# Four stacked attention layers on one core: VectorE takes the first attention's maxima off its scores, raw x goes into them, and the residual stays transposed up to the fourth attention

### What is the reference?

```python
# layer 0: RMS norm, attention with 16 heads of 64, residual
normed = x * rsqrt(mean(x**2) + 1e-6) * norm_w
scores = (normed @ wq) . (ctx @ wk)              # per head
x1 = x + (softmax(scores) @ (ctx @ wv)) @ wo
# layer 1: causal attention with 16 heads of 8, residual, layer norm, gelu MLP
att = softmax(causal(q1 . k1) / sqrt(8)) @ v1
y1 = layernorm(att + x1, ln_g, ln_b)
x2 = gelu(y1 @ W1.T + b1) @ W2.T + b2 + y1
# layer 2: attention with one head, residual
x3 = softmax((x2 @ Wq.T + bq) . (ctx @ Wk.T + bk)) @ (ctx @ Wv.T + bv) + x2
# layer 3: masked attention with 16 heads of 8, output weights, two layer norms, relu MLP
a = softmax(mask(q3 . k3) / sqrt(128)) @ v3 @ w_out + b_out
y3 = layernorm(a + x3, g1, beta1)
out = layernorm(relu(y3 @ w_ff1 + b_ff1) @ w_ff2 + b_ff2 + y3, g2, beta2)
```

### Which lines change?

The scores of layer 0 are made of x itself, transposed as it was loaded; 1/rms is now the scale of the exponential. VectorE subtracts each tile's maxima while it moves the scores from PSUM to SBUF, and the exponential works in SBUF. The output of layer 0, the down product of layer 1 and the output of layer 2 are made transposed, with the operands of each product swapped, and are added to a transposed residual. Layer 1's layer norm still needs rows, so its stage `at1` also transposes `xT["1"]` into a region `x1`; layer 3 adds `qT["3"]` back in rows by a product with the identity in `w3`. The probabilities of layer 2 are divided by their sums before they are transposed. GpSimd no longer makes layer 1's bias (`norm1`) and `x3_bias`. All lists of stages are new.

```diff
 ORDER["loop"]
-        "tensor": ("fold_k_1 y1T_1 h1_0 h1_1 xnT_1 s0_0 f1_0 max0_0 x2T_0 sub0_0 s2_0 s0_1 f1_1 max0_1 p2T_0 x2T_1 sub0_1 s2_1 "
-                   "fold_v_0 fold_v_1 p2T_1 p0T_0 o2_0 o2_1 ctx1 q3T_0 p0T_1 q3T_1 s3_0 o0_0 s3_1 max3_0 o0_1 st3_0 x1T_0 max3_1 "
...
+        "tensor": ("fold_k_1 y1T_1 xnT_1 h1_0 s0_0 f1_0 s0_1 s2_0 h1_1 fold_v_1 fold_v_0 p2T_0 f1_1 ctx1 o2_0 s2_1 p0T_0 p2T_1 "
+                   "s3_0 o0_0 o2_1 p0T_1 max3_0 s3_1 o0_1 st3_0 max3_1 q1_0 st3_1 pv3_0 s1_0 pv3_1 q1_1 at3_0 at3_1 s1_1 a3T_0 "
...
+        "vector": ("stats4- y1T_0 fold_k_0 fold_k_1 y1T_1 squares xnT_1 s0_00 s0_01 f1_0 s0_10 s2_0 s0_11 rsum2_0 sums0_0 f1_1 "
...
 VectorE
-                def maxima0(g):
-                    region_max(("s0", g, 0), "1", g, 0)
-                    link(region_max(("s0", g, 1), "1", g, 1)[0])
-                    max_split("0", "1", g, "p (t s a) -> p t s a")
+                def less_max0(g, t):
+                    ins, free = region_max(("s0", g, t), "0", g, t)
+                    link(ins)
+                    ps, _, _ = opened(("s0", g, t))
+                    dve.tensor_tensor(out=prob[:, g, t, :].rearrange("p (h k) -> p h k", k=KL),
+                                      in0=ps[:, :].rearrange("p (h k) -> p h k", k=KL),
+                                      in1=nmax["0"][:, g, t * HEADS:(t + 1) * HEADS].unsqueeze(2).broadcast_to([P, HEADS, KL]),
+                                      op=ALU.add).then_inc(free, 1)
-                def input_over_rms():
...
 output0
-                    dve.tensor_tensor(out=x1[:, g, :, :], in0=tiles_of(ps), in1=x_in[:, g, :, :], op=ALU.add).then_inc(free, 1)
+                    dve.tensor_tensor(out=xT["1"][:, g, :], in0=ps[:, 0:QL], in1=xT0[:, g, :], op=ALU.add).then_inc(free, 1)
+                def x2_T(g):
...
+                    dve.tensor_tensor(out=xT["3"][:, g, :], in0=ps[:, 0:QL], in1=y_bias["1"][:, g, :], op=ALU.add).then_inc(free, 1)
+                def normalise2(g):
...
+                    link(dve.reciprocal(rsum2[:, g, :], sums2[:, g, :]))
+                    dve.tensor_tensor(out=prob2[:, g, :, :], in0=prob2[:, g, :, :],
+                                      in1=rsum2[:, g, :].unsqueeze(2).broadcast_to([P, TILES, KL]), op=ALU.mult).then_inc(prob2_ready, 1)
 ScalarE
+                def input_T(g):
+                    act.wait_ge(x_split, turn * G + g + 1)
+                    drain(("xnT", g, 0), xT0[:, g, :], lambda ps: ps[:, 0:QL])
-                        b = burst("sub0", g, t)
-                        act.activation(prob[:, g, t, :], psum[b.region][:, :], ACT.Exp).then_inc(drained[b.region], 1)
+                    act.activation(prob[:, g, t, :], prob[:, g, t, :], ACT.Exp,
+                                   scale=rs[:, turn % 2, g * TILES + t:g * TILES + t + 1]).then_inc(exps_ready, 1)
+                def y_bias1(g):
+                    act.activation(y_bias["1"][:, g, :], psum[b.region][:, 0:QL], ACT.Identity, bias=col("b2c"),
+                                   scale=col("ln_gc")).then_inc(drained[b.region], 1)
 TensorE
-                def less_max0(g):
-                    ready(("max0", g, 0))
-                    for t in TS:
-                        b = burst("sub0", g, t)
-                        for c in range(0, HEADS, 8):
-                            last = mm(psum[b.region][:, c * KL:(c + 8) * KL], nmaxT["1"][:, g, t * P:(t + 1) * P], spread[:, c:c + 8, :],
-                                      start=False, stop=True, skip_group_check=True)
 output0
-                    for t in TS:
-                        for c in range(PAIRS):
-                            last = mm(ps[:, t * D:(t + 1) * D], probT["1"][:, g, c, t * P:(t + 1) * P], fold_v[:, g, c, :],
-                                      start=(c == 0), stop=(c == PAIRS - 1))
+                    for c in range(PAIRS):
+                        last = mm(ps[:, 0:QL], fold_v[:, g, c, :], probT["1"][:, g, c, :], start=(c == 0), stop=(c == PAIRS - 1))
+                def attention1(g):
+                    attention("1", g)
+                    transpose_tiles(("x1", g, 0), lambda t: xT["1"][:, g, t * P:(t + 1) * P])
+                def down_T(g):
+                    ready(("h1", g, 0))
+                    ps, full = open_(("f1", g, 0))
+                    for c in range(CHUNKS_FF):
+                        last = mm(ps[:, 0:QL], w2T[:, c, :], hT[:, g, c, :], start=(c == 0), stop=(c == CHUNKS_FF - 1))
+                def out3(g):
...
+                        mm(ps[:, t * D:(t + 1) * D], qT["3"][:, g, rows_of], ident[:, :], start=True, stop=False)
+                        last = mm(ps[:, t * D:(t + 1) * D], xT["3"][:, g, rows_of], w_out[:, :], start=False, stop=True)
-                    pe.wait_ge(xn_ready, turn * G + g + 1)
-                    transpose_tiles(("xnT", g, 0), lambda t: xn[:, g, t, :])
+                    pe.wait_ge(x_loaded, 16 * (turn + 1))
+                    transpose_tiles(("xnT", g, 0), lambda t: x_in[:, g, t, :])
```

More of the change, by code:

```diff
@@ L77 @@
     **each("xnT", "small"), **each("fold_v", "big"),
-    **each_tiles("s0", "big"), **each("max0", "small"), **each_tiles("sub0", "more s0"), **each_tiles("p0T", "big"),
-    **each("o0", "small"), **each("x1T", "small"), **each("q1", "small"), **both_halves("s1", "big"),
-    **each("max1", "small"), **both_halves("st1", "big"), **each("pv1", "small"), **each("at1", "small"),
+    **each_tiles("s0", "big"), **each_tiles("p0T", "big"),
+    **each("o0", "small"), **each("q1", "small"), **both_halves("s1", "big"),
+    **each("max1", "small"), **both_halves("st1", "big"), **each("pv1", "small"), **{"at1_%d" % g: [("at1", g, 0, "small"), ("x1", g, 0, "small")] for g in SEQS},
     "ctx3": [("ctx_k3", 0, 0, "small"), ("ctx_v3", 0, 0, "small")],
@@ L83 @@
 BACK = {
-    **each("y1T", "small"), **each("h1", "big"), **each("f1", "small"), **each("x2T", "small"), **each("s2", "small"),
-    **each("p2T", "small"), **each("o2", "big"), **each("q3T", "small"), **both_halves("s3", "big"), **each("max3", "small"),
+    **each("y1T", "small"), **each("h1", "big"), **each("f1", "small"), **each("s2", "small"),
+    **each("p2T", "small"), **each("o2", "big"), **both_halves("s3", "big"), **each("max3", "small"),
     **both_halves("st3", "big"), **each("pv3", "small"), **each("at3", "small"), **each("a3T", "small"), **each("w3", "small"),
@@ L133 @@
 ROOMY = {
-    "first": ("at1_0 at1_1 ctx3 l3_full o0_0 o0_1 pv1_0 q1_0 x1T_0").split(),
-    "loop": ("at3_1 ctx3 f3_0 max0_1 max3_0 pv1_1 pv3_1 q3T_0 xnT_0 y3T_1").split(),
-    "last": ("a3T_0 f1_0 f1_1 f3_0 p2T_1 pv3_1 s2_0 w3_0 w3_1 x2T_1 y1T_1 y3T_0 y3T_1").split(),
-}
-FRONT_ITEMS = {*FRONT, *WEIGHTS, "squares", "bias_sums", "xn", "sums0_0", "sums0_1", "mask", "key_blocks1", "key_blocks3",
-               "stats1", "norm1", "st1_00", "st1_01", "st1_10", "st1_11"}
+    "first": ("at1_0 ctx3 ctxT l3_full pv1_0 pv1_1 q1_0").split(),
+    "loop": ("at3_0 ctxT f1_0 f1_1 f3_0 f3_1 o0_1 pv1_0 pv1_1 q1_1 s2_1 xnT_0 y3T_0 y3T_1").split(),
+    "last": ("a3T_1 at3_1 f1_0 f1_1 f3_0 p2T_0 p2T_1 pv3_0 pv3_1 s2_1 y1T_1 y3T_1").split(),
+}
+FRONT_ITEMS = {*FRONT, *WEIGHTS, "xT_0", "xT_1", "squares", "bias_sums", "xn", "sums0_0", "sums0_1", "mask", "key_blocks1", "key_blocks3",
+               "stats1", "norm1", "s0_00", "s0_01", "s0_10", "s0_11", "exp0_00", "exp0_01", "exp0_10", "exp0_11",
+               "st1_00", "st1_01", "st1_10", "st1_11"}
 def passes():
@@ L309, in build @@
         xT = {l: sb("xT" + l, [P, G, QL]) for l in "13"}
[L310 to L313, removed]
+        x_hi, x_lo = (sb(n, [P, G, QL], f32r) for n in ("x_hi", "x_lo"))
+        xT0 = sb("xT0", [P, G, QL])
+        junk = sb("junk", [P, G * TILES, D])
+        ss, ms, rs = sb("ss", [P, G * TILES]), sb("ms", [P, G * TILES]), sb("rs", [P, 2, G * TILES])
+        nmax = {l: sb("nmax" + l, [P, G, TILES * HEADS]) for l in "013"}
         nmax_hl = {l: sb("nmax_hl" + l, [P, G, TILES, STACKS, GROUP]) for l in "13"}
@@ L320, in build @@
         rsum["0"] = rsum["1"]
-        x1, x2 = (sb(n, [P, G, TILES, D]) for n in ("x1", "x2"))
-        x3 = x2
         qT = {l: sb("qT" + l, [P, G, QL]) for l in "13"}
         fold_k_lo = sb("fold_k_lo", [P, G, HEADS, KL], f32r)
-        y_hi, y_lo = (sb(n, [P, G, QL], f32r) for n in ("y_hi", "y_lo"))
+        y_hi, y_lo = ({l: sb(n + l, [P, G, QL], f32r) for l in "13"} for n in ("y_hi", "y_lo"))
         attT = {l: early[:, n:n + 1024].rearrange("p (g a q) -> p g a q", g=G, a=2) for l, n in (("1", 6144), ("3", 5120))}
@@ L332, in build @@
         z = {l: pre[l][:, :, :, :].rearrange("p g t n -> p (g t) n") for l in "134"}
-        y_bias = {l: sb("y_bias" + l, [P, G * TILES, D]) for l in "13"}
-        x3_bias = sb("x3_bias", [P, G * TILES, D])
+        y_bias = {"1": sb("y_bias1", [P, G, QL]), "3": sb("y_bias3", [P, G * TILES, D])}
         nmax2, sums2, rsum2 = sb("nmax2", [P, G, TILES]), sb("sums2", [P, G, TILES]), sb("rsum2", [P, G, TILES])
@@ L352, in build @@
```

(154 more changed lines are left out.)

72 lines of the change are left out of this document (33 added, 39 removed), and 47 rows, old and new, of the table ORDER.

### What did one profiled run look like?

The page is one execution under the profiler, slowest core; times in us unless marked ns, Lnnn a source line. Parts: engine busy times, 40 slices in busy tenths (PEclk is TensorE's granted clock), DMA queues, the critical chain, the costliest instruction groups (busy, mean ns, idle before and its releaser), DMA issues.

```text
span 651.0 us, 13848 instructions
## 1 busy us (share of the span) xinstructions
PE 600.1 (92%) x5474; PEld 476.1 (73%) x5474; DVE 407.4 (63%) x1035; ACT 355.5 (55%) x716; POOL 177.4 (27%) x186
## 2 busy tenths in 40 slices
PE   3898899999999999999999999999999999998765
PEld 3766686769686886779686886779686887777535
DVE  2494557476865677476865677476866677473433
ACT  2443476367545767367646667366636667356242
POOL 4030124023150414223150405223150405123013
PEclk9999899999999999999999999999999999999587
DMA  7300000000000000100000000100010000000001
GB/s 219 81 1 18 2 9 1 18 3 1 2 25 18 1 2 1 41 3 2 1 25 18 2 2 1 42 2 1 2 25 19 1 2 1 17 2 3 0 1 33
DMA packets 18640, 10.48 MB, mean 16 GB/s; under 512 B 3344, under 2 KB 17936, under 8 KB 18576
## 3 DMA queue, kind: packets, MB, share of 16 engines
q1 hardware_dynamic: 18576, 9.58, 5.4%
HBM read 7.48 MB, written 2.10 MB: 15 GB/s over the span
## 4 chain that ended last, share of the span: by engine, by line
PE 86%; DVE 5%; ACT 4%; issue 2%; DMA 1%; POOL 1%; DVEq 0%; SPq 0%
PE ps_big L1195 14%; PE ps_small L1236 8%; PE ps_small L1335 6%; PE ps_big L1268 5%; PE ps_big L1286 5%; PE ps_big L1179 4%; PE ps_big L1227 4%; PE ps_big L1162 4%; PE ps_small L1053 4%; PE ps_big L1335 3%; PE ps_big L1301 3%; PE ps_small L1301 3%; PE ps_big L1215 2%; PE ps_small L1244 2%; PE ps_big L1261 1%
## 5 line engine op out<-in xcount | busy, mean ns | idle before, releaser
L797 DVE TENSOR_REDUCE nmax<-ps_big 128x16 f32<-128x1024 f32 x96 | 114.6, 1222 | 88.1 <-PE ps_big L1268 67.7
L599 ACT ACTIVATE probT<-ps_big 128x1024 f32<-128x1024 f32 x64 | 62.1, 1021 | 89.6 <-PE ps_big L1290 89.6
L499 POOL TENSOR_TENSOR early<-early,rsum 128x1024 f32<-128x1024 f32 x16 | 44.1, 2753 | 160.6 <-DVE rsum L829 160.6
L610 ACT ACTIVATE hT<-ps_big,cols 128x256 f32<-128x256 f32 x128 | 49.4, 482 | 16.2 <-PE ps_big L1195 16.1
L507 POOL TENSOR_TENSOR rstd<-var,half_power 128x4 f32<-128x4 f32 (+1 forms) x26 | 25.2, 968 | 107.7 <-DVE var L853 107.7
L1236 PE MATMUL ps_small<-fold_v,probT 128*128 128x128 f32 x448 | 53.0, 277 | 0.0
L1236 PEld LDWEIGHTS ps_small<-fold_v,probT 128*128 128x128 f32 x448 | 51.1, 192 | 2.3 <-issue 2.3
L627 ACT ACTIVATE pre<-pre,shift,rstd 128x128 f32<-128x128 f32 x92 | 37.9, 484 | 17.9 <-POOL shift L508 17.9
L495 POOL TENSOR_TENSOR rs<-ms,half_power 128x4 f32<-128x4 f32 x8 | 8.1, 1019 | 143.4 <-DVE ms L776 143.4
L1195 PE MATMUL ps_big<-y_hi,up_hi 128*128 128x256 f32 x128 | 39.2, 306 | 1.3 <-DVEq L889 1.2
L828 DVE TENSOR_REDUCE sums<-early 128x16 f32<-128x1024 f32 x32 | 38.0, 1187 | 1.1 <-DVE x L897 1.1
(11 more groups left out here) (264 smaller groups left out, 1408.8 us busy)
## 6 DMA issues: line engine op xcount, KB each, us to landing
x_in<-x SPq DMA_DIRECT2D x8, 256.0 KB, 2.9
out<-pre SPq DMA_DIRECT2D x7, 256.0 KB, 2.4
early<-L_xattn_wk SPq DMA_DIRECT2D x1, 512.0 KB, 3.7
early<-L_xattn_wq SPq DMA_DIRECT2D x1, 512.0 KB, 4.5
early<-L_xattn_wv SPq DMA_DIRECT2D x1, 512.0 KB, 6.9
early<-L_xattn_wo SPq DMA_DIRECT2D x1, 512.0 KB, 8.5
c_in<-ctx SPq DMA_DIRECT2D x8, 64.0 KB, 2.3
m_in<-mask_Bx1x1xS_if SPq DMA_DIRECT2D x8, 64.0 KB, 3.2
```

The costliest lines, as they stand in the source:

```text
L499: pool.tensor_tensor(out=prob[:, g, 1, :].rearrange("p (h k) -> p h k", k=KL), in0=prob[:, g, 1, :].rearrange("p (h k) -> p h k", k=KL), i ...
L599: act.activation(probT[l][:, g, 4 * half:4 * half + 4, :], psum[b.region][:, :].rearrange("p (c q) -> p c q", q=QL), ACT.Exp, scale=scale) ...
L610: last = act.activation(hT[:, g, c, :], psum[b.region][:, c * QL:(c + 1) * QL], ACT.Gelu if l == "1" else ACT.Relu, bias=col(("b1_c%d" if ...
L797: return dve.tensor_reduce(out=nmax[l][:, g, part * HEADS:(part + 1) * HEADS], in_=ps[:, :].rearrange("p (h k) -> p h k", k=KL), op=ALU.ma ...
```

### How fast was the old version?

| | |
|---|---|
| time, median of 3 runs | 651.37 us (649.83 to 651.51) |
| the profiled execution's own time | 652.8 us |
| its span | 651.0 us |
| granted TensorE clock, mean | 0.973 |
| TensorE (PE) busy | 600.1 us, 92% |
| VectorE (DVE) busy | 407.4 us, 63% |
| ScalarE (ACT) busy | 355.5 us, 55% |
| GpSimd (POOL) busy | 177.4 us, 27% |
| share of PE in the chain that ended last | 86% |

### What was expected?

The prediction took TensorE to bound the kernel: 1.21 us of work a sequence, 19 us for 16, plus 4 us of a removed wait, 23 us in all, gave 629 us, between 620 and 641.

### Did it help?

The kernel now needs 3.6% less time.

The changed kernel takes 628.37 us (median of 4 runs, 627.52 to 628.58) against 651.41 us before; the ratio is 0.9638, with a 95% interval of 0.962 to 0.9655. The forecast was 629 us. The profiled span went from 651.0 to 625.7 us. The profiled execution before was 1.4 us slower than its median and the one after 0.9 us faster, so some 2.2 of these 25.3 us are not the change's.

A forecast was written before the change was run, and what follows sets the result against it.

The forecast's parts named there:

- TensorE bounds the kernel, so what counts is the work taken from it: Loop: TensorE is busy 73.19 of 75 us at full clock, VectorE 49.52, so work taken from TensorE counts first.
- The sum of the work, 1.21 us a sequence: TensorE: 1.00 subtraction + 0.88 transposes - 0.22 new transposes - 0.45 identity product = 1.21 us a sequence, 19 us for 16.
- the identity product at 0.45 us a sequence: Product with the identity added in w3, put a little under the 0.55 us the same number of matmuls takes there.
- The products that were turned around: Products with operands swapped keep their columns; no change counted for them.
- The wait after layer 1's down product, counted at half, 4 us in all: Wait before x2's transposes, up to 0.66 us for most sequences, some 8 us; half counted, new waits eating the rest.
- The way to the other side, the added 1.16 us of VectorE exposed at each of 32 tiles: Layer 0's scores: TensorE, short of regions, waits; 37 us in, 23 out, near 665 us; chance of slower 0.06.

### Why was the prediction right, and where its reasoning was not?

**The main cause of the 23 us.** The change takes a net 2.42 us a turn off TensorE, and it takes out the chain through ScalarE that would have kept the old kernel from being paid in full for that. The work: two subtractions by product (1.99 us a turn) and eight pairs of transposes (8 x 0.22 us) go, two pairs (0.44 us) and four identity products of 0.22 us (0.89 us) come in, 1.99 + 1.76 - 0.44 - 0.89 = 2.42 us, some 19 us in eight turns; beyond that, a row of waits in the last turn became some 3 us shorter. A turn became 2.79 us shorter (72.92 to 70.13). The chain: with some 1.6 us a turn of the subtraction left out of the old kernel and nothing else changed, a turn became only 0.77 us shorter (72.15), and the kernel took 646.88 us. With three pairs of transposes a sequence put back into the new kernel, 1.31 us a turn, the turn became 1.18 us longer (71.31), ratio to the kernel before 0.979 against 0.9638. So in the new kernel TensorE's work counts at nine tenths of its length where those transposes stand, and in the old one at about half where the subtraction stood.

**"TensorE bounds the kernel, so what counts is the work taken from it": nearly right for the kernel after, wrong for the kernel before.** The prediction read this off the busy share, 73.19 of 75 us. The old kernel with the subtraction cut showed that TensorE was in step with a second chain of nearly the same length: x2 is transposed, ScalarE copies it (0.39 us), loads the exponential's table (1.28 us), takes the exponential of a tile (1.04 us), and only then is the region free for the next scores. With less work on TensorE, it waited for the copy; with that wait taken away as well, it waited for the exponential, and the turn stayed at 72.19 us. The change removes this chain, by its data and by its lists: x2 comes out transposed already, and VectorE frees the scores' region before the exponential. For the kernel after "nearly" has to stand: TensorE's share of the chain that ended last fell from 86% to 77%, and VectorE's rose from 5% to 11%. Once a turn that chain runs through the maxima and additions of layer 0's scores, and of 1.85 us of products added among these scores only 1.13 came out in the turn.

The Trainium skill, on its page "Perfetto Trace Analysis" in the section on identifying the most-contended engine, says that the busy share of matmuls is not a good measure of how close TensorE is to the roofline, because its instructions are pipelined. How close this kernel is to that was not measured; what the runs show is that the busy share does not tell what sets the pace either: at 71.12 us busy in a turn of 72.93, taking out some 1.6 us of products gave back 0.77.

The time for loading the table is the one that the Trainium skill's page "ScalarE: Activation LUTs" gives in its section on what such a load costs, about 1283 ns; the trace agrees, with 1.28 us.

**The sum of the work, 1.21 us a sequence: right.** It is 2.42 us a turn, and its added term, the identity product at 0.45 us a sequence, measured 0.44 (two pieces of 0.22 us). The products that were turned around kept their cost: the output of layer 0 took 7.34 us a turn and takes 7.30.

**The wait after layer 1's down product, counted at half, 4 us in all: near in sum, partly by luck.** Beyond the 19.4 us of work the medians moved by 3.7 us. In the loop the turn lost 0.37 us beyond the work (2.79 - 2.42). But TensorE's idle time in a turn is almost what it was: 1.81 us before (71.12 busy of 72.93) and 1.76 after (68.37 of 70.13). So nearly all of the old wait was replaced by others, and not half. A turn of the kernel before, with the busy time of PE, PEld, DVE, ACT and POOL and the granted clock:

```profile
214.68:287.61 72.93, 71.12 (x668) 56.79 (x667) 49.13 (x124) 43.53 (x90) 21.37 (x21) 1.00 0.04 10
```

One of the new waits is among the scores of layer 0, where TensorE stands for regions that VectorE has yet to free: a fourth product for each of these scores, 1.85 us a turn, made the turn only 1.13 us longer, so up to 0.72 us a turn of such waiting was there to be filled. Where the 0.37 us lie is not shown. At the two ends it went another way, and the prediction says nothing of them:
- The last stretch, where little overlaps, became 5.49 us shorter in the profiles. From the end of the second down product of layer 1 to the first scores of layer 3 it takes 5.01 us (580.44 to 585.45) where it took 8.35 (599.90 to 608.25). The transposes and copies of x2 and x3 no longer stand in that row, nor do two pieces of ScalarE that its old list had there, the last norm (1.53 us) and the exponential's table (1.28 us):

```profile
600.54 1.53 ACT pre L627 x4
602.07 0.27 ACT xT L563
602.36 1.28 ACT L619
```

  The granted clock was 0.67 in that row before and 1.00 after, but the row took 7.86 us at 0.88 in the old kernel with the subtraction cut, so most of the gain is not the clock's. What follows the row became 2.5 us shorter (42.75 to 40.25), at a granted clock of 0.70 and 0.80. There the clock is enough to explain it: the old kernel with the subtraction cut took 42.80 us at 0.70, and with layer 2's scores made from a constant as well 38.53 us at 0.81:

```profile
606.20:649.00 42.80, 28.19 (x214) 20.86 (x214) 16.50 (x51) 12.03 (x24) 9.82 (x15) 0.70 0.05 13
```
```profile
603.27:641.80 38.53, 23.24 (x214) 17.46 (x214) 16.42 (x51) 12.07 (x24) 9.82 (x15) 0.81 0.05 14
```

- The stretch up to the middle of the first turn gained nothing (76.25 us against 76.14, at a granted clock of 0.96 and 0.98), although TensorE had less to do there. Its first transposes of probabilities wait 2.8 us for VectorE's addition. With seven eighths of that addition left out the stretch took 75.11 us, at 0.99.

**The way to the other side, the added 1.16 us of VectorE exposed at each of 32 tiles: did not come.** With seven eighths of the addition left out, a turn became 0.44 us shorter (69.69 us), and the whole kernel about 5 us (623.04 us), not 37.

**What stays open.** How much of the gain the new order alone is worth. The new stages in the old order took 792.37 us, but places for the new stages had to be chosen, and TensorE waited 42.8 us there for VectorE's division of layer 2's probabilities. It shows that those lists do not serve the new stages, and no more. So the removal of the chain and the new lists are not told apart, and no run took the whole chain out of the old kernel to see its work paid in full.

### What carries over to other kernels?

An engine that is busy 97% of a turn may still be in step with a chain of the same length through other engines, and work taken off it is then paid back only in part. Before work is counted one for one, follow what its removal uncovers: which copy it hid, what stands behind that copy in the copier's own list, and which buffer the last of them frees. A change that moves work to another engine is best joined with one that shortens the chain through that engine, and lists of work made for the old flow of data may not serve the new one: here they took 792.37 us.

### What did the hardware show unexpectedly?

TensorE's granted clock fell where it had to wait most. It did so in the last stretch, where little overlaps: 0.78 there before the change and 0.88 after it, while the turns of the loop keep 1.00. And it fell within a turn in the one run with long waits there. With the new stages in the old order it was busy for 76.24 of 93.82 us in a turn, at a mean granted clock of 0.91, so for part of the turn at the lower of its two levels, 1.2 GHz; the kernel after, busy for 68.37 of 70.13 us, keeps 1.00. The two turns, the old order first:

```profile
255.13:348.95 93.82, 76.24 (x609) 58.85 (x609) 54.12 (x119) 43.87 (x87) 17.53 (x18) 0.91 0.03 8
```
```profile
208.87:279.00 70.13, 68.37 (x609) 52.96 (x609) 52.02 (x118) 46.38 (x90) 17.54 (x18) 1.00 0.04 11
```

The same 609 recorded matmuls are busy for 7.9 us longer in the slower run, so in that run the waits cost TensorE more than their own length.
